# Layer 0's edge softmax in chunks of six groups in place of four, its sums eight slots behind the gathers

**Trace summary.** One profiled execution on the slowest core, in us unless ns is written; L12 is line 12 of the kernel. 1 busy time (PEld: TensorE's weight loads), 2 busy tenths in 40 slices (PEclk: granted clock), 3 DMA queues, 4 the chain that ended last, 5 costly groups with the idle time before them and its releaser, 6 DMA issues. The chain is left out here.

```text
span 2088.5 us, 37580 instructions
## 1 busy us (share of the span) xinstructions
PE 1767.4 (85%) x9605; PEld 1433.7 (69%) x9606; DVE 1280.1 (61%) x4780; ACT 1098.9 (53%) x3122; POOL 964.9 (46%) x1083
## 2 busy tenths in 40 slices
PE   4788888787788289999999486999999999877998
PEld 3456665566565179999999365777777777657886
DVE  6568886667777811111111697999999999864211
ACT  2366667777775223333332232767777777744332
POOL 0767777766654311111110536777777777300000
PEclk8899998989989589999999798999999999979998
DMA  4645555444440655555553524554454555300000
GB/s 145 159 110 142 135 132 133 128 110 120 117 103 14 214 208 183 177 177 185 189 181 129 127 84 119 131 145 125 129 132 132 130 130 129 63 8 6 19 19 22
DMA packets 144201, 252.64 MB, mean 121 GB/s; under 512 B 36658, under 2 KB 98920, under 8 KB 143912
## 3 DMA queue, kind: packets, MB, share of 16 engines
q0 software_dynamic: 45408, 124.48, 23.1%
q1 hardware_dynamic: 89460, 118.58, 18.2%
q10 hardware_dynamic: 9172, 7.75, 1.1%
HBM read 229.87 MB, written 20.85 MB: 120 GB/s over the span
## 5 line engine op out<-in xcount | busy, mean ns | idle before, releaser
L1660 POOL DMA_INDIRECT re_mix_sum_xn_of_sources<-h_table,src_by_step x420 | 403.8, 961 | 207.8 <-issue 94.8
L2532 POOL DMA_INDIRECT _and_layer_el_of_sources<-el_table,src_by_step x420 | 400.4, 953 | 169.6 <-issue 94.4
L2190 PE MATMUL ps<-re_mix_sum_xn_of_sources,_mix_sum_weighted_onehot 128*128 128x257 f32 x840 | 286.7, 442 | 22.7 <-DVE edge_sums L1904 18.8
L3093 PE MATMUL ps<-_and_layer_el_of_sources,ance_and_weighted_onehot 128*128 128x257 f32 x840 | 259.7, 396 | 32.9 <-DVE xn_then_edge_sums L2890 30.9
L3059 PE MATMUL ps<-combine_and_layer_er,e_and_layer_dst_onehot_T 128*128 x840 | 258.1, 391 | 19.5 <-DMA _and_layer_el_of_sources<-el_table,src_by_step 12.9
L1019 ACT ACTIVATE experts_hidden_T<-ps,experts_g_b_b 128x128 f32<-128x128 f32 x448 | 127.6, 368 | 270.3 <-PE ps L1062 270.3
L1904 DVE TENSOR_TENSOR edge_sums<-edge_sums,ps 128x257 f32 x399 | 165.0, 414 | 110.9 <-PE ps L2190 83.0
L1062 PEld LDWEIGHTS ps<-experts_xe_T,experts_expert_w 128*128 128x128 f32 x1792 | 210.4, 193 | 5.6 <-DVE experts_xe_T L985 1.5
L1062 PE MATMUL ps<-experts_xe_T,experts_expert_w 128*128 128x128 f32 x1792 | 211.0, 276 | 2.1 <-DVE experts_xe_T L985 2.1
L1073 PE MATMUL ps<-expert_w,experts_hidden_T 128*128 x896 | 202.8, 379 | 0.8 <-DVE experts_y_rows L993 0.8
L3093 PEld LDWEIGHTS ps<-_and_layer_el_of_sources,ance_and_weighted_onehot 128*128 128x128 f32 x840 | 154.6, 194 | 68.6 <-DVE xn_then_edge_sums L2890 43.5
(11 more groups left out here) (458 smaller groups left out, 3114.3 us busy)
## 6 DMA issues: line engine op xcount, KB each, us to landing
experts_expert_w<-in_eW SPq DMA_DIRECT2D x56, 1024.0 KB, 5.0
score_mix_sum_rel_bcast<-rel_by_step_rows SPq DMA_DIRECT2D x84, 160.0 KB, 3.2
bine_and_layer_rel_bcast<-rel_by_step_rows SPq DMA_DIRECT2D x105, 128.0 KB, 3.1
expert_w<-in_eW SPq DMA_DIRECT2D x8, 1024.0 KB, 10.6
y_by_slot<-experts_y_rows ACTq DMA_DIRECT2D x56, 128.0 KB, 1.7
re_mix_sum_xn_of_sources<-h_table,src_by_step POOLq DMA_INDIRECT x420, 2.9
_and_layer_el_of_sources<-el_table,src_by_step POOLq DMA_INDIRECT x420, 3.1
h_table<-xn_and_x SPq DMA_DIRECT2D x5, 642.5 KB, 6.5
```

Of the source, the lines that this page charges most:

```text
L1660: nc.gpsimd.indirect_dma_start(got[:, g % LANES, j, :], None, S.htab_dram, bass.IndirectOffsetOnAxis(ap=S.srcX[:, g * GROUP + j:g * GROUP ...
L2190: mm(ps[:, sums_bank(m), 0:D + 1], hotw[:, g % 2, j, :], got[:, g % LANES, j, :], start=True, stop=True).then_inc(ph["sums_psum"], 1)
L2532: nc.gpsimd.indirect_dma_start(got[:, g % LANES, j, :], None, S.eltab_dram, bass.IndirectOffsetOnAxis(ap=S.srcX[:, g * FOUR + j:g * FOUR + ...
L3093: mm(ps[:, sums_bank(m), 0:D + 1], hotw[:, g % 2, j, :], got[:, g % LANES, j, :], start=True, stop=True).then_inc(ph["sums_psum"], 1)
```

**Starting point.**

| what | us |
|---|---|
| median of three runs | 2094.37 |
| lowest and highest | 2093.3, 2100.32 |
| profiled execution, its own time | 2090.21 |
| profiled execution, its span | 2088.5 |
| TensorE busy in the span | 1767.4 |
| VectorE busy | 1280.1 |
| ScalarE busy | 1098.9 |
| GpSimd busy | 964.9 |

**Reference program.**

```python
h = x @ Wv + bv
q = h @ wq + bq
k = h @ wk + bk
e = q[src] + k[dst]
c = jnp.where(e > 0, e, NEG_SLOPE * e)
m = jax.ops.segment_max(c, dst, num_segments=n)
ex = jnp.exp(c - m[dst])
s = jax.ops.segment_sum(ex, dst, num_segments=n)
attn = ex / s[dst]
msg = h[src] * attn[:, None]
out = jax.ops.segment_sum(msg, dst, num_segments=n)
```

**Patch.** A chunk is six groups (30 steps) in place of four, so there are 14 chunks in place of 21. In a slot the group weighed is seven behind (five before), the group summed eight behind (six before), and the stage has 92 slots in place of 90. The ring keeps its ten lanes. Nothing else is edited; the number of steps, gathers, matrix products and additions stays.

```diff
-    LANES, CHUNK = 10, 4
+    LANES, CHUNK = 10, 6
     STEPS_C = CHUNK * GROUP
     CHUNKS = GROUPS // CHUNK
     ON_ACT0 = 5
     ALL_ON_ACT = 33
     THIRD_BANK = 165
-    WEIGH, SUM = 5, 6
+    WEIGH, SUM = 7, 8
     SLOTS0 = GROUPS + SUM
```

**Estimate beforehand.** GpSimd's own pace of 1.26 us a gather was taken to bound the middle of layer 0's edge stage. Costs of 8 and 7 us at the ends less 12 us returned late made +3 us, to 2097 us, range 2082 to 2114.

**Outcome.** Change in run time: +0.27%.

| | before | after |
|---|---|---|
| median of 20 runs, us | 2092.47 | 2098.77 |
| lowest and highest | 2086.21, 2101.97 | 2095.1, 2104.53 |
| profiled execution, its span | 2088.5 | 2096.1 |
| VectorE busy in the span | 1280.1 | 1251.2 |
| first gather issued, last gather issued | 56.0, 614.4 | 56.8, 617.6 |

The kernel is slower by 0.27%: the ratio is 1.0027, 95% interval 1.0016 to 1.0037 (the two medians by themselves differ by 6.3 us, 0.30%). VectorE is busy 28.9 us less for seven chunks less, 4.1 us a chunk, and the time has not fallen.

The account below looks back on a forecast made before the run.

Parts of the forecast that it names:

- The first sum moves two slots and costs 8 us: At the stage's start: first sum moves from slot 6 to 8, and the 51st gather waits for it; 8 us charged.
- In the middle GpSimd's pace leaves nothing to win: From 180 to 415 us GpSimd issues gathers at its own pace, 1.26 us each, so fewer chunks win nothing there.
- A chunk costs 5 us, and 12 us come back in the late stretch: From 415 to 615.4 us: 2.4 fewer chunks of softmax work at 5 us each return 12 us.
- Two more groups to sum at the end cost 7 us: After the last weights six groups are left to sum where four were; two more cost 6.6 us, say 7.
- The sum, +3 us to 2097: Whole kernel: first sum +8, end +7, late stretch -12 make +3 us, to 2097 us.
- the 0.3% that the prediction held likeliest: Whole kernel: time within 0.3% of before, chance 0.38, against 0.27 faster and 0.35 slower.
- The way to end slower: Gathers run only two slots ahead; GpSimd, held back in chunk-work slots, loses 1.5 us in each of 12 chunks: 2115 us.

**Why the time hardly moved, and where the prediction was right.**

**The main cause.** Fewer chunks did save work, but the change turned GpSimd's gathers from a stream with room to spare into the one that decides when the stage ends. The ring kept ten lanes while sums moved two slots further behind the gathers. The 51st gather, which needs the first lane back, waited 15.0 us where it had waited 4.2. After that GpSimd issued a gather every 1.25 us without a pause to the 415th microsecond (187 gathers in 235 us both before and after) and could not catch up. VectorE's saved time came back as waits for gathers, 34.1 us where there had been none. Runs show it from two sides. With a fifth of the gathers left out the change took 2072.67 us, 26 us less, while the kernel before with the same left out took 2094.15, no less than it did whole (ratio 1.0000). Of the gain 19.6 us lay in the middle, between the first sums of groups 0 and 36, and 7.7 from the first sum of group 72 to the end. With one lane more, and so one slot of lead, the change took 2085.35 us, 13 us less and 0.4% below the kernel before; with only the rows of constants left out that had made room for that lane, it stayed at 2099.98.

**The first sum moves two slots and costs 8 us.** Right in kind, a little small. The first sum came at 134.71 us, 10.6 us later than the 124.08 before. The two slots were indeed shorter than the 16.0 us that they had taken with sums, 12.3 us on VectorE (120.95 to 133.22).

**In the middle GpSimd's pace leaves nothing to win.** Right, and it was worse than nothing: the sum put 0 there. From the first sum of group 0 to that of group 36 the kernel before needed 222.5 us, 6.2 a group, which is just under five gathers at 1.25 us; it drew on the four slots of lead that it had built up: the scores of its second chunk began 25.1 us after the last gather that they need, those of its tenth 11.6 us after it. The change began this stretch with its lead spent, took 227.5 us and fell 5.0 us further behind. With a fifth of the gathers left out, the stretch took 207.9 us with chunks of six and 223.0 with chunks of four, so 15 us were there to be had, and GpSimd's pace kept them back.

**A chunk costs 5 us, and 12 us come back in the late stretch.** The cost was a little too high and the return near. That a scan costs as much for 30 rows as for 20 held (0.46 us for either). VectorE's busy time fell by 28.9 us for seven chunks, 4.1 us each. From group 36 to group 72 the change made up 12.3 us, though that stretch begins at 346 us and not at 415 as the prediction had it. The gathers did not cap this part: with a fifth of them left out, the chunk of six took 239.9 us for it, with all of them 238.9.

**Two more groups to sum at the end cost 7 us.** Right in size: from the first sum of the last chunk to the last sum it took 658.57 - 638.75 = 19.8 us, and 12.7 before. From the first sum of group 72 to the end the change lost only 4.2 us, since what came before the last chunk was faster by some 3 us. The end has a cost that the prediction did not name: VectorE waited 10.67 us for the last gather before it could score the last chunk.

**The sum, +3 us to 2097.** Measured 2098.77, 6.3 us above the 2092.47 of the kernel before, twice the 3 us of the sum; the time itself came as near as it did because the median of the kernel before had moved down by 2 us. The ratio is 1.0027: inside the 0.3% that the prediction held likeliest, and clear of the noise. In the two traces the terms (to the first sum, from there to the first sum of the last chunk, and the drain) are +10.6, -10.2 and +7.1, for +8, -12 and +7 forecast. The first is 2.6 us over, the second 1.8 short, and in the second a loss of 5.0 in the middle hides behind returns of 12.3 and 2.9 later.

**The way to end slower.** The prediction named the two slots of lead: GpSimd would be held back in the slots with chunk work and lose 1.5 us in each chunk. The lead did cost, but not that way. It acts as a stock that is spent in the fill: by 180 us GpSimd had issued 85 gathers where it had issued 91 before. From 180 to 415 us it was held back by 0.4 us in all and still could not refill the stock, as it issued back to back; later the ring itself allowed no more than two slots. After 180 us its waits for sums, beyond the 0.30 us that lie between any two gathers, add up to 12.6 us, fewer than the 18.2 before. From its second chunk on, the change scored a chunk 2.9 to 5.5 us after the start of the last gather that the chunk needs; before, it was never under 9.5. With eight lanes and chunks of four, which have that lead and none of the longer lag, the kernel took 2108.46 us, 13 us more than the kernel before; with the longer lag and chunks of four in ten lanes it took 2104.02, 11 us more. How much of the change's loss is the late first sum and how much the short lead is not separated further: the two act through the same gate.

The end of a gather's entry in the trace must not be read as the time when its data is there. The entry in the trace lasts 0.95 us, and the data lands 2.9 us after issue (median in the trace of the kernel before). The Trainium skill, "Perfetto Trace Analysis", section "DMA Instruction — SWDGE (GPSIMD)", says why: the profiler ends such an instruction when the last DSP (a processor inside GpSimd) has written its descriptors, not when data has moved. The trace agrees: the last gather's entry began at 617.62 us and ended by 618.6, and the last chunk's scores, which waited for its data, ran at 623.07.

**What to carry to other kernels.**

When work is taken off the engines that set the pace, look at the stream that feeds them first: at 1.25 us times five gathers, 6.25 us, against slots of 6.2 us, GpSimd was level with them, and only its lead of four slots hid it. A ring's depth, less the lag from filling to freeing, is that lead; if the lag grows, the ring has to grow with it or the gain is bounded by the feeder. To see whether the feeder is the limit, leave out some of its work in both versions and compare: here that told 0 us from 26. The old version alone does not warn, as it read 0 although the feeder was level with the rest.

**What the runs showed of the hardware.**

Gathers of 128 rows issued from GpSimd start 1.25 us apart in every kernel of this study where nothing holds them: 0.95 us that the trace shows as busy and 0.30 us between two of them that it puts down to issue. GpSimd therefore looks 76% busy (178.02 of 235 us) in a stretch where it issues back to back. An engine shown as three quarters busy can be the limit; the spacing of its starts shows it, and the busy share does not.
